# Building the token table of a mixture-of-experts kernel in DRAM instead of with one-hot products

**Profile.** One profiled execution on the slowest core, in us unless ns is written; L12 is line 12 of the kernel. 1 busy time (PEld: TensorE's weight loads), 2 busy tenths in 40 slices (PEclk: granted clock), 3 DMA queues, 4 the chain that ended last, 5 costly groups with the idle time before them and its releaser, 6 DMA issues.

```text
span 508.1 us, 9617 instructions
## 1 busy us (share of the span) xinstructions
PE 471.7 (93%) x2722; PEld 321.4 (63%) x2723; DVE 284.6 (56%) x934; ACT 233.2 (46%) x522; POOL 160.1 (32%) x159
## 2 busy tenths in 40 slices
PE   6799999999999999887699999999999999999980
PEld 5667777777777776566585656566665666666560
DVE  4278989898989898975912332223332223332230
ACT  2279787878787879841002222222222222222220
POOL 5320212121212121101740444444444444444422
PEclk9999999999999999999969999999999999999997
DMA  5957474737373736000010222232222232222321
GB/s 167 250 165 247 133 253 132 254 125 257 122 260 120 242 116 216 28 31 27 0 38 15 43 41 41 42 50 52 41 41 41 43 50 52 41 42 41 46 28 21
DMA packets 37415, 50.24 MB, mean 99 GB/s; under 512 B 4944, under 2 KB 24016, under 8 KB 37392
## 3 DMA queue, kind: packets, MB, share of 16 engines
q1 hardware_dynamic: 24752, 34.23, 20.9%
q0 software_dynamic: 7824, 11.15, 13.7%
q10 hardware_dynamic: 4816, 4.59, 2.8%
HBM read 23.73 MB, written 9.44 MB: 65 GB/s over the span
## 4 chain that ended last, share of the span: by engine, by line
PE 68%; DVE 13%; issue 6%; DMA 6%; ACT 2%; POOL 2%; SPq 1%; ACTq 0%; POOLq 0%; DVEq 0%
PE bank L1138 26%; PE bank L1154 12%; PE bank L1001 6%; DVE probs L685 4%; PE bank L988 4%; PE bank L1015 3%; PE bank L1147 3%; PE bank L929 3%; PE bank L967 3%; DMA out_rows<-y,scatter_row 2%; DVE xn_b L664 2%; DMA x_in<-in_x 2%; PE bank L1128 2%; POOL fields L478 1%; DVE probsT L693 1%
## 5 line engine op out<-in xcount | busy, mean ns | idle before, releaser
L1138 PE MATMUL bank<-w_sb,rowsT 128*128 x312 | 147.3, 596 | 0.8 <-ACT rowsT L602 0.7
L524 ACT ACTIVATE probs<-probs,neg_max 128x256 f32<-128x256 f32 x256 | 113.8, 502 | 9.3 <-DVE neg_max L685 8.9
L880 DVE TENSOR_TENSOR hid<-bank,sig 128x512 f32<-128x512 f32 x39 | 27.0, 691 | 147.1 <-ACT sig L594 147.1
L462 POOL DMA_INDIRECT out_rows<-y,scatter_row x39 | 61.9, 1586 | 128.3 <-DVE y L887 119.3
L685 DVE CUSTOM_DVE_ANT_0 probs<-bank,penalty 128x256 f32<-128x256 f32 x256 | 95.3, 417 | 12.1 <-PE bank L988 8.3
L602 ACT ACTIVATE rowsT<-bank 128x256 f32<-128x256 f32 x39 | 14.9, 383 | 155.9 <-PE bank L1128 155.9
L1138 PEld LDWEIGHTS bank<-w_sb,rowsT 128*128 128x128 f32 x312 | 55.6, 191 | 43.0 <-issue 41.6
L1001 PE MATMUL bank<-ident,probs 128*128 128x128 f32 x512 | 78.7, 279 | 0.0
L1154 PE MATMUL bank<-w_sb,hidT 128*128 x312 | 73.8, 380 | 0.9 <-ACT hidT L598 0.9
L1001 PEld LDWEIGHTS bank<-ident,probs 128*128 128x128 f32 x512 | 59.2, 143 | 17.2 <-issue 10.1
L1154 PEld LDWEIGHTS bank<-w_sb,hidT 128*128 128x128 f32 x312 | 56.5, 191 | 7.6 <-issue 1.6
(11 more groups left out here) (135 smaller groups left out, 500.3 us busy)
## 6 DMA issues: line engine op xcount, KB each, us to landing
w_sb<-in_L_ffn_W SPq DMA_DIRECT2D x24, 512.0 KB, 4.9
q_stack<-q_parts SPq DMA_DIRECT2D x62, 128.0 KB, 2.3
k_stack<-k_parts SPq DMA_DIRECT2D x60, 128.0 KB, 2.3
out_rows<-x_res SPq DMA_DIRECT2D x8, 256.0 KB, 2.2
xn_rows<-xn_b SPq DMA_DIRECT2D x8, 256.0 KB, 2.5
c_in<-in_ctx ACTq DMA_DIRECT2D x7, 256.0 KB, 4.9
x_in<-in_x ACTq DMA_DIRECT2D x7, 256.0 KB, 5.0
mask_in<-in_mask_BxS_ik ACTq DMA_DIRECT2D x7, 128.0 KB, 6.0
```

Of the source, the lines that this page charges most:

```text
L462: pool.indirect_dma_start(out=out, out_offset=bass.IndirectOffsetOnAxis(ap=scatter_row[:, j:j + 1], axis=0), in_=y[j % 2][:, :], in_offset ...
L524: ins = act.activation(probs[:, n % NSM, t, :], probs[:, n % NSM, t, :], ACT.Exp, bias=neg_max[:, n % NSM, t:t + 1], scale=-1.0)
L1138: ins = pe.matmul(dst[par][:, :], rowsT[:, par, k * P:(k + 1) * P], w[:, bass.ds(e * (KC * H) + k * H, H)], start=k == 0, stop=k == KC - 1)
```

**Starting point.**

| | before |
|---|---|
| time, median of 3 runs | 511.44 us |
| time of the profiled execution | 509.89 us |
| its span | 508.1 us |
| mean granted TensorE clock | 0.98 |
| TensorE (PE) busy | 471.7 us (93%) |
| VectorE (DVE) busy | 284.6 us (56%) |
| ScalarE (ACT) busy | 233.2 us (46%) |
| GpSimd (POOL) busy | 160.1 us (32%) |
| direct loads of q_stack by SyncE, issue to landing, median | 2.3 us |

**Reference program.**

```python
x = x + tanh(g_xattn[0]) * attention(layernorm(x), ctx, ctx, mask, Wq, Wk, Wv)
x = x + tanh(g_ffn[0]) * ffn(layernorm(x), Wg, W1, W2, W3)

def ffn(x, Wg, W1, W2, W3):
    logits = einsum('bsd,de->bse', x, Wg)
    top_vals, top_idx = top_k(logits, 2)
    probs = softmax(top_vals)
    weights = einsum('bsk,bske->bse', probs, one_hot(top_idx, 8))
    for e in range(8):
        u = x @ W1[e]
        v = x @ W2[e]
        y = (u * sigmoid(u) * v) @ W3[e]
        out = out + y * weights[..., e][..., None]
    return out
```

**Patch.** Each expert gets a region of 2048 rows in a DRAM table, filled at first with blank entries (a spare token row, weight 0). Tokens are routed in three chunks of token columns: 0 to 9 in round 6, 10 to 13 in round 8, 14 and 15 after it. For each chunk VectorE chooses two experts and computes weights, TensorE counts the tokens before each one, and GpSimd writes the entries (token, weight) by indirect transfers of 128 entries, one for each column and choice. Chunk 0 is written in round 7, ten transfers ahead of the residual add and ten behind the second norm's power. At the end VectorE computes each tile's first table row, and SyncE reads every tile's 128 entries with a direct load. The one-hot matrices, the fields and the matmuls over them are gone, and 46 warming products stand ahead of the experts.

```diff
+CHUNKS = ((0, 10), (10, 14), (14, 16))
+CAP = TOKENS
+TABLE_ROWS = (E - 1) * CAP + (TILES + 1) * P
...
+            def entries_of(j, landed):
+                row = sp.value_load(tile_row[0:1, bass.ds(j, 1)], min_val=0, max_val=TABLE_ROWS - P)
+                sp.dma_start(entries[:, bass.ds(2 * j, 2)], table[bass.ds(row, P), :]).then_inc(landed, 16)
+
+            sp.wait_ge(tile_rows_made, 1)
+            sp.wait_ge(tabled, 16 * TOP * TT)
...
+            def enter(c, part=0, parts=1):
+
+                first, stop = CHUNKS[c]
+                columns = (stop - first) // parts
+                pool.wait_ge(slots_made, c + 1)
+                if c == 0:
+                    pool.wait_ge(table_blank, 16)
+                pool.wait_ge(entries_made, TOP * (c + 1))
+                for t in range(first + part * columns, first + (part + 1) * columns):
+                    for k in range(TOP):
+                        pool.indirect_dma_start(out=table, out_offset=bass.IndirectOffsetOnAxis(
+                            ap=slot[:, k, t:t + 1].bitcast(u32), axis=0), in_=entry[:, t, k, :], in_offset=None).then_inc(tabled, 16)
...
+                if now and not nxt:
+                    enter(0, 0, 2)
                 if prev and (now or nxt):
                     pool.wait_ge(x_copied, b)
...
                     pool.tensor_tensor(ln2_rs[:, :], ln2_ve[:, :], neg_half[:, :], ALU.pow).then_inc(rstd2, 1)
+                if now and not nxt:
+                    enter(0, 1, 2)
...
             one_round(B, 0, now=False, nxt=False)
 
+            for c in (1, 2):
+                enter(c)
+
             def gather_rows(j):
                 if j == 0:
-                    pool.wait_ge(gather_made, 1)
                     pool.wait_ge(xn2_stored, 16 * B)
+                    pool.wait_ge(zeros_stored, 16 * 2)
...
-            for k in range(TOP):
-                pool.wait_ge(tile_hot_made, k + 1)
-                for f, value in enumerate((token_1[:, :], weight_hi[:, k, :], weight_lo[:, k, :])):
-                    if (k, f) != (TOP - 1, FIELDS - 1):
-                        pool.tensor_tensor(fields[:, k, :, f, :], tile_hot[:, k, :, :], over_tiles(value), ALU.mult).then_inc(fields_made, 1)
...
+                    if chunk is not None:
+                        for k in range(TOP):
+                            if n == CHOOSE[chunk][k]:
+                                choose(chunk, k)
+                        if n == WEIGHTS[chunk]:
+                            weights(chunk)
+                        if n == RANKS[chunk]:
+                            ranks(chunk)
...
+            def count_before(c):
+
+
+                first, stop = CHUNKS[c]
+                n = stop - first
+                found = ps_place(c)
+                pe.wait_ge(chosen, c + 1)
...
+                pe.matmul(found[:, 0:(n + 1) * E], before[:, :], columns(first, stop + 1), start=True, stop=False)
+                for shift in range(1, n + 1):
+                    ins = pe.matmul(found[:, shift * E:(n + 1) * E], ones[:, :], columns(first, stop + 1 - shift),
+                                    start=False, stop=shift == n)
+                ins.then_inc(ranks_made, 1)
...
-            keep_warm(WARM_TABLE)
-            for k in range(TOP):
...
-                for t in range(TT):
-                    ins = pe.matmul(ps_table[:, 0:FIELDS * TPAD], row_hot[:, k, t, :],
-                                    fields[:, k, t, :, :].rearrange("p f j -> p (f j)"),
-                                    start=(k, t) == (0, 0), stop=(k, t) == (TOP - 1, TT - 1))
-            ins.then_inc(table_made, 1)
+            one_round(B, 0, now=False, nxt=False, chunk=1)
+            count_before(2)
             keep_warm(WARM_GATHER)
```

More of the change, by code:

```diff
@@ L51, in flamingo_moe @@
 def flamingo_moe(nc, x, ctx_in, mask, g_x, g_f, wq, wk, wv, wg, w1, w2, w3, out):
-    xn_rows = nc.dram_tensor("xn_rows", (TOKENS, D), fp32, kind="Internal").ap()
+    xn_rows = nc.dram_tensor("xn_rows", (TOKENS + P, D), fp32, kind="Internal").ap()
+    table = nc.dram_tensor("table", (TABLE_ROWS, 2), i32, kind="Internal").ap()
     x_t = x.rearrange("b (t p) d -> b p t d", p=P)
@@ L81, in flamingo_moe @@
         neg_half = sb("neg_half", [P, QT])
-        count_i = sb("count_i", [P, P], i32)
-        count = sb("count", [P, P])
-        rank_i = sb("rank_i", [P, E], i32)
         rank = sb("rank", [P, E])
[L86 to L89, removed]
         tile_start = sb("tile_start", [P, TPAD])
+        region = sb("region", [P, E])
         gate_x = sb("gate_x", [P, 1])
         gate_f = sb("gate_f", [P, 1])
-        zero_rows = sb("zero_rows", [P, D])
+        zero_rows = w3_sb[:, E * HC * D - D:E * HC * D]
+        staging = w3_sb[:, E * HC * D - 2 * D:E * HC * D - D].bitcast(i32)
+        rank_i, region_i, start_i = staging[:, 0:E], staging[:, E:2 * E], staging[:, 2 * E:2 * E + TPAD]
+        blank = w3_sb[0:BLANKS, (E - 1) * HC * D:(E - 1) * HC * D + 4 * P].bitcast(i32)
         logits = sb("logits", [P, TT, E])
+        CT = max(stop - first for first, stop in CHUNKS)
+        r_max = sb("r_max", [P, TOP, CT])
+        r_first = sb("r_first", [P, TOP, CT])
+        pick = sb("pick", [P, TOP, CT, E])
+        picked = sb("picked", [P, TOP, CT, E])
+        r_eq, r_rest = picked[:, 0, :, :], picked[:, 1, :, :]
+        place = sb("place", [P, CT, E])
+        either = sb("either", [P, TT + 1, E])
+        counted = sb("counted", [P, 2, E])
+        slot = sb("slot", [P, TOP, TT], i32)
+        entry = sb("entry", [P, TT, TOP, 2], i32)
+        diff = sb("diff", [P, CT])
+        e_diff = sb("e_diff", [P, CT])
+        den = sb("den", [P, CT])
         x_in = sb("x_in", [P, QT, D])
@@ L130, in flamingo_moe @@
             wq_raw, wk_raw = probsT[:, 0, :, :], probsT[:, 1, :, :]
[L135 to L146, removed]
         scan_e = sb("scan_e", [P, 3, SCAN_E + E])
-        earlier = sb("earlier", [P, TT + 1, E])
         n_up = sb("n_up", [P, E], i32)
@@ L151, in flamingo_moe @@
         base_e = sb("base_e", [P, E])
[L152 to L163, removed]
+        step_e = sb("step_e", [P, E])
+        passed_by = sb("passed_by", [P, TILES])
+        tile_row = sb("tile_row", [P, TILES], i32)
+        entries = sb("entries", [P, 2 * TILES], i32)
         reached = sb("reached", [P, TILES, E])
@@ L231, in flamingo_moe @@
         x2_stored, xn2_stored, zeros_stored = sem("x2_stored"), sem("xn2_stored"), sem("zeros_stored")
+        blanks_made, table_blank = sem("blanks_made"), sem("table_blank")
         route = sem("route")
         diff_made, e_diff_made = sem("diff_made"), sem("e_diff_made")
+        chosen, ranks_made, place_out = sem("chosen"), sem("ranks_made"), sem("place_out")
         scan_zeros = sem("scan_zeros")
[L235 to L238, removed]
+        entries_made, slots_made, tabled = sem("entries_made"), sem("slots_made"), sem("tabled")
+        expert_made, tile_rows_made = sem("expert_made"), sem("tile_rows_made")
+        entries_in = [sem(f"entries_in{i}") for i in range(len(ENTRY_GROUPS))]
         gathered = [sem(f"gathered{i}") for i in range(RB)]
@@ L273, in flamingo_moe @@
         WARM_LAST = {ROWS: 10, NORMS2: 2, LOGITS: 10}
-        WARM_TABLE, WARM_BETWEEN, WARM_GATHER = 19, 1, 8
+        WARM_GATHER = 46
+        CHOOSE = ((6, 8), (3, 3))
+        EXPS = (10, 4)
+        WEIGHTS = (13, 12)
+        RANKS = (15, 4)
         def rounds(engine, one_round, first, last):
@@ L363, in _ @@
             one_round(B, 0, nxt=False)
+            def entries_of(j, landed):
[3 more added lines that the diff above has]
+            sp.wait_ge(tabled, 16 * TOP * TT)
+            first = 0
+            for landed, stop in zip(entries_in, ENTRY_GROUPS):
+                if stop - first > 4:
+                    with sp.Fori(first, stop) as j:
+                        entries_of(j, landed)
+                else:
+                    for j in range(first, stop):
+                        entries_of(j, landed)
+                first = stop
             sp.wait_ge(scattered, 16 * TILES)
@@ L426, in _ @@
                                      base=0, pattern=[[1, P]], channel_multiplier=-1))
[L427 to L436, removed]
-            assert made[0] == CONSTS
-            pool.dma_start(out[TOKENS:TOKENS + P, :], zero_rows[:, :]).then_inc(zeros_stored, 16)
+            const(pool.iota(rank_i, pattern=[[-1, E]], base=E, channel_multiplier=0))
+            const(pool.tensor_copy(rank[:, :], rank_i))
+            const(pool.iota(start_i, pattern=[[P, TPAD]], base=0, channel_multiplier=0))
+            const(pool.tensor_copy(tile_start[:, :], start_i))
+            const(pool.iota(region_i, pattern=[[CAP, E]], base=0, channel_multiplier=0))
+            const(pool.tensor_copy(region[:, :], region_i))
+            const(pool.tensor_copy(counted[:, 0, :], region_i))
+            const(pool.iota(entry[:, :, :, 0], pattern=[[P, TT], [0, TOP]], base=0, channel_multiplier=1))
```

(162 more changed lines are left out.)

83 lines of the change are left out of this document (19 added, 64 removed).

**After the run.** The kernel now needs 4.5% more time.

The kernel after takes 535.2 us (median of four runs, 534.63 to 535.86), the kernel before 511.19 us in the same comparison: 1.0453 times as long, 95% interval 1.0421 to 1.0484 (the factors here and below compare the single runs of both kernels, and so are not quite the quotients of the medians). That is 24.0 us slower, and outside the forecast range. The profiled execution took 534.63 us, with a span of 532.8 us (508.1 before); TensorE was busy for 481.3 us and VectorE for 278.7, against 471.7 and 284.6.

The account below looks back on a forecast made before the run. The prediction took TensorE to bound the expert loop and its 46 warming products to bound the gain ahead of it. 6.4 - 3.5 - 2.5 + 0.8 = 1.2 us gained gave 510.2 us, range 504 to 518.

Parts of the forecast that it names:

- gain of 6.4 us behind attention: Between attention and experts: the row table goes, 12 indirect transfers come; first expert transpose at 258.4 us, 6.4 us less.
- 5.2 us inside it: Inside the attention rounds: 3.5 us for routing in round 6 and 2.5 for the held residual add, less 0.8 back.
- 1.7 us to land: After the last of 12 late entry transfers ends on GpSimd at 249.8 us: 1.7 us allowed for it to land.
- 2.8 us allowed for SyncE: Before the first gather: 2.8 us for SyncE to read the first row and fetch its entries.
- I take 3.5 us of it as visible: Round 6: VectorE routes ten columns, about 19 steps of 0.27 us, some 5 us; 3.5 us of it lost.
- Some 2.5 us: Round 7: ten transfers ahead hold the residual add, and VectorE behind it, some 2.5 us beyond the shift.
- 0.8 us for the shorter choice in round 8: Round 8 chooses fewer columns than before, which gives 0.8 us back.
- the 1.25 that I took from the gathers: GpSimd's entry transfers were taken to follow each other at the spacing of the gathers, 1.25 us.
- The other side that I had named: Entry transfers cost GpSimd 1.59 plus 0.30 us like scatters: about 520 us; slower by over 0.5% had chance 0.34.
- the forecast bound: Ahead of the experts: TensorE's 46 warming products take 20.3 us, end near 257.5, and bound the 6.4 us gain.

**Why the prediction was wrong.**

The main cause of the slowdown is that the routing table packs its entries side by side: each indirect transfer of GpSimd writes 128 entries of 8 bytes to DRAM, and within each expert's region an entry lies right behind the one before, written by the same transfer or one close to it. With the same transfers, the same work and the entries 64 bytes apart the kernel took 516.1 us instead of 535.2. Of the 24.0 us lost, 19.1 go with the packing (18.6, if each kernel is counted from the kernel before beside it). Their small size alone is not what costs: they stayed 8 bytes in the spread table.

The forecast was 510.2 us, a range of 504 to 518, as a gain of 6.4 us behind attention less 5.2 us inside it. Step by step:

- "1.7 us to land" for the last entry transfer failed. The last one counted as landed 11.1 us after GpSimd began it. The 1.7 us had no row behind it; the nearest that the prediction had was 2.3 us for direct loads. With twelve packed transfers alone and none in front, the last still took 8.6 us, and 6.8 in a second kernel of that kind; 2.1 us was the landing with the entries apart. With the twenty early transfers already gone, leaving these twelve out gave 8.5 us. The 2.8 us allowed for SyncE to fetch the first entries were 3.7 (279.18 to 282.89).
- A stall of the other engines by these writes was put at nothing. In round 7, the last round that scores a batch, with the twenty early transfers under way, ScalarE and VectorE stand for 7.4 and 8.4 us and TensorE behind them, and the granted clock is at 0.50 from 230 to 238 us. Leaving the twenty transfers out gave 14.5 us; having them read instead of write gave 10.9 us of these. So the writes are at fault, not GpSimd's indirect transfers as such and not the longer straight-line program (rounds 5 and 6 stand outside the loop after the change). The two ordinary stores beside them took 20.8% of the DMA engines' time from 214 to 238 us, where they take 6.5% with the entries apart. What the two engines waited for inside the chip is not shown: the profile names no releaser, and no run took that apart. The trace has no packet of the instruction queues between 214 and 238 us; they come from 238 us on, behind the stall, so it does not show that late instructions were what the engines waited for. The transfers and stores that should have landed in that stretch have no landing in the record, so I can only say that the stall goes away with the packed writes.
- "I take 3.5 us of it as visible", for routing ten columns inside round 6, was mis-sized: leaving that routing out gave 8.2 us, of which 6.6 are there when the last rows are in DRAM; most of the rest is a sooner landing of the packed transfers. The steps were as long as I took them, about 0.27 us from start to start. What I missed, as far as the trace shows it, is that they come in bursts of six and seven, and that TensorE starves behind a burst: 20 and 24 matmuls in two stretches of 4 us where it runs 39 and 36 without them. The granted clock then fell to 0.69. No run spread the bursts out.
- "Some 2.5 us" for the residual add that waits behind ten transfers on GpSimd held: it came 9.3 us late, 7.0 of which were already there when TensorE began the round's first output transposes, which leaves 2.3. The 0.8 us for the shorter choice in round 8 was not measured by itself. The transfers took 0.96 us of GpSimd and 0.30 between them, 1.26 us against the 1.25 that I took from the gathers. The other side that I had named (entry transfers as dear as the adding scatters, 1.89 us each, 520 us) therefore did not happen.
- The gain of 6.4 us behind attention is real once the entries are apart. From the last rows in DRAM to the first expert transpose the kernel before took 30.0 us; with entries 32 bytes apart it takes 24.3 us (243.83 to 268.09), and the 46 warming products end it, as the forecast bound said. In the changed kernel as it stands it was 31.8 us.

The parts add up roughly: 19.1 us for the packing, 6.6 for the routing in round 6, 3.6 for the early transfers as such (taken from the run in which they read, against none), less 5.7 won behind attention, make 23.6 us, against 24.0 measured. (With the whole 8.2 us of the routing it is 25.2.) The 19.1 us hold both the late landing and the stall.

Two statements of the Trainium skill bear on this. In "DMA: Bandwidth & Descriptors", section "Anatomy of one DMA — SWDGE (gpsimd) path", most of the 2 us of a transfer is put down to the receipt of the write from the target memory, longest where that is HBM. The 2.1 us of the spread transfers agree with that, and the 6.8 to 11.1 us of the last packed ones, whose data are no larger, are in line with a receipt that comes late, which no run here shows by itself. The same page of the Trainium skill, section "Specifications", says that a transfer below 512 B is a read-modify-write. By that rule alone packed and spread entries would cost the same, since both are 8 B; the measurement puts 19.1 us between them, and it decides.

**What to carry to other kernels.**

Before scattering small records into DRAM, ask how close two of them that are in flight together can lie: 8 bytes apart the last landing took 6.8 to 11.1 us and, with twenty more such transfers in an attention round, other engines stood still; 32 bytes apart it took 2.1 us, for a factor of four in table size. Distances between 8 and 32 bytes, and other sizes of record, were not tried. Take a landing time from a row of the same kind of transfer, or measure it by itself; a landing of loads says nothing of packed scattered writes. And when extra steps go into a stage in which two engines are both full, count them at more than their own length (some 5 us of steps cost 6.6 to 8.2 here). Breaking up the bursts is worth a try, which was not made here: the engine that is starved can also lose its clock.

**What the runs showed of the hardware.**

- At one size, the distance set the cost of scattered 8-byte writes to DRAM: last landing 11.1 us after its issue began at 8 bytes apart, 2.1 us at 64 and at 32 bytes (kernel times 535.2, 516.1 and 516.5 us).
- GpSimd did not slow down meanwhile; it issued a transfer every 1.25 to 1.26 us in every one of these kernels. The backlog is seen only in the landing: with twelve packed transfers in a row the median was 5.8 us and the last 8.6.
- While such writes were under way, engines that have nothing to do with them stood still, 7.4 us of ScalarE and 8.4 us of VectorE in one round, and ordinary stores held the DMA engines for 20.8% of their time instead of 6.5%. The standstill was gone when the same transfers read from DRAM or wrote with the entries apart; by which path it comes is open.
- A starved TensorE in round 6 (20, then 24 matmuls in 4 us each) was granted 1.00, then 0.69, and 1.00 in both stretches when it was fed (39 and 36 matmuls).
